# Layer 0 of a compressed interaction network: all seven parts in high and low halves, in rings of four

## The diff under test

All seven parts of a block from block 2 on are taken in halves, not four. The halves z0h and z0l stay at four slots each and become rings: part i writes slot i mod 4, and parts 4, 5 and 6 wait until TensorE has used parts 0, 1 and 2 of the same block. Part 6 comes last in place of part 5, the last part has 78 rows. The places of the parts (L0_AT), of the high halves of the pairs (ZH_AT, ZH_EARLY_AT), of the sum over d (SUM_AT), of the halves of x1 (HIGH_AT, LOW_AT) and of the scalars (SCALARS_AT) move in the queues of TensorE, ScalarE and VectorE, and GpSimd's low halves of parts 0, 1 and 6 are put into its queue. The split of w0 covers seven parts.

```diff
-L0_AT = {(0, 5): 0, (0, 7): 1, (0, 9): 2, (1, 1): 3, (1, 3): 4, (1, 5): 6, (1, 8): 5}
-L0_AT_FIRST = {(1, 6): 0, (1, 8): 1, (2, 0): 2, (2, 2): 3, (2, 4): 4, (2, 6): 6, (2, 8): 5}
+L0_AT = {(0, 6): [0], (0, 8): [1], (1, 2): [2], (1, 3): [3], (1, 7): [4], (2, 1): [5], (2, 3): [6]}
+L0_AT_FIRST = {(1, 6): [0], (1, 8): [1], (2, 0): [2], (2, 2): [3], (2, 4): [4], (2, 6): [5], (2, 8): [6]}
-SPLIT = [2, 3, 4, 5]
-L0_END = 5
+SPLIT = list(range(L0T))
+L0_END = 6
 NS = len(SPLIT)
-ZH_AT = {(0, 2): 3, (0, 4): 4, (1, 1): 5}
-ZH_EARLY_AT = {(3, 4): 2}
+HIGHS, LOWS = 4, 4
+ZH_AT = {(0, 0): 3, (0, 4): 4, (1, 2): 5, (1, 3): 6}
+ZH_EARLY_AT = {(2, 2): 0, (2, 5): 1, (3, 5): 2}
-SUM_AT, SUM_AT_FIRST = (2, 2), (3, 0)
-HIGH_AT = {(2, 4): 0, (3, 0): 1, (3, 2): 2}
+SUM_AT = (2, 0)
+SUM_AT_FIRST = (3, 0)
+HIGH_AT = {(2, 3): 0, (3, 1): 1, (3, 4): 2}
-LOW_AT = {(2, 3): 0, (3, 0): 1, (3, 1): 2}
+LOW_AT = {(2, 3): 0, (3, 1): 1, (3, 3): 2}
-SCALARS_AT = {(2, 2): 0, (2, 3): 1, (3, 1): 2}
+SCALARS_AT = {(2, 3): 0, (3, 1): 1, (3, 2): 2}
...
+def rows_of(k):
+    return F * len(range(SPT * k, min(SPT * k + SPT, SHIFTS)))
...
-        z0h = sb("z0h", [128, NS * COLS], F32R)
-        z0l = sb("z0l", [128, NS * COLS], F32R)
+        z0h = sb("z0h", [128, HIGHS * COLS], F32R)
+        z0l = sb("z0l", [128, LOWS * COLS], F32R)
...
+        def high_slot(i):
+            return z0h[0:rows_of(i), COLS * (i % HIGHS):COLS * (i % HIGHS) + COLS]
...
 # GpSimd, pair_low_part(b, k)
                 pool.wait_ge(z0h_ready, (b - 2) * NS + i + 1)
-                pool.tensor_tensor(z0l[0:ROWS, c], pairs[0:ROWS, k, :], z0h[0:ROWS, c].bitcast(F32),
+                pool.wait_ge(l0_steps, L0T * b + (SPLIT[i - LOWS] + 1 if i >= LOWS else 0))
+                pool.tensor_tensor(low_slot(i), pairs[0:rows_of(k), k, :], high_slot(i).bitcast(F32),
                                    ALU.subtract).then_inc(z0l_ready, 1)
...
 # GpSimd, block_of
                     pair_low_part(b + 1, 5)
+                    pair_low_part(b + 1, 6)
                 if gather_ahead:
                     gather(2)
...
                     gather(8)
                 if ahead2:
+                    pair_low_part(b + 2, 0)
+                    pair_low_part(b + 2, 1)
+                if gather_ahead:
+                    gather(9)
+                if ahead2:
                     pair_low_part(b + 2, 2)
-                if gather_ahead:
-                    gather(9)
...
 # ScalarE, pair_high_part(b, k)
                 act.wait_ge(z0_ready, (b - 1) * L0T + k + 1)
-                act.wait_ge(l0_steps, L0T * b)
-                act.activation(z0h[0:ROWS, c], pairs[0:ROWS, k, :], ACT.Copy).then_inc(z0h_ready, 1)
+                act.wait_ge(l0_steps, L0T * b + (SPLIT[i - HIGHS] + 1 if i >= HIGHS else 0))
+                act.activation(high_slot(i), pairs[0:rows_of(k), k, :], ACT.Copy).then_inc(z0h_ready, 1)
...
 # TensorE, layer0(b, k)
-                    pe.matmul(ps0[:, :], w0h[0:ROWS, w], z0h[0:ROWS, c], start=False, stop=False)
-                    pe.matmul(ps0[:, :], w0h[0:ROWS, w], z0l[0:ROWS, c], start=False, stop=False)
-                    pe.matmul(ps0[:, :], w0l[0:ROWS, w], z0h[0:ROWS, c], start=False, stop=(k == L0_END)).then_inc(l0_steps, 1)
+                    pe.matmul(ps0[:, :], w0h[0:rows_of(k), w], high_slot(i), start=(k == 0), stop=False)
+                    pe.matmul(ps0[:, :], w0h[0:rows_of(k), w], low_slot(i), start=False, stop=False)
+                    pe.matmul(ps0[:, :], w0l[0:rows_of(k), w], high_slot(i), start=False, stop=(k == L0_END)).then_inc(l0_steps, 1)
```

More of the change, by code:

```diff
@@ L58 @@
 assert all(p.count("a") == SLOTS and p.count("d") <= SLOTS for p in PATTERN)
-L0_AT = {(0, 5): 0, (0, 7): 1, (0, 9): 2, (1, 1): 3, (1, 3): 4, (1, 5): 6, (1, 8): 5}
-L0_AT_FIRST = {(1, 6): 0, (1, 8): 1, (2, 0): 2, (2, 2): 3, (2, 4): 4, (2, 6): 6, (2, 8): 5}
-TURN_AT, TURN_AT_FIRST = (0, 8), (1, 5)
+L0_AT = {(0, 6): [0], (0, 8): [1], (1, 2): [2], (1, 3): [3], (1, 7): [4], (2, 1): [5], (2, 3): [6]}
+L0_AT_FIRST = {(1, 6): [0], (1, 8): [1], (2, 0): [2], (2, 2): [3], (2, 4): [4], (2, 6): [5], (2, 8): [6]}
+TURN_AT = (0, 8)
+TURN_AT_FIRST = (1, 5)
 WARMING = 3
-SPLIT = [2, 3, 4, 5]
-L0_END = 5
+SPLIT = list(range(L0T))
+L0_END = 6
 NS = len(SPLIT)
-ZH_AT = {(0, 2): 3, (0, 4): 4, (1, 1): 5}
-ZH_EARLY_AT = {(3, 4): 2}
+HIGHS, LOWS = 4, 4
+ZH_AT = {(0, 0): 3, (0, 4): 4, (1, 2): 5, (1, 3): 6}
+ZH_EARLY_AT = {(2, 2): 0, (2, 5): 1, (3, 5): 2}
 assert sorted([*ZH_AT.values(), *ZH_EARLY_AT.values()]) == SPLIT
-SUM_AT, SUM_AT_FIRST = (2, 2), (3, 0)
-HIGH_AT = {(2, 4): 0, (3, 0): 1, (3, 2): 2}
+SUM_AT = (2, 0)
+SUM_AT_FIRST = (3, 0)
+HIGH_AT = {(2, 3): 0, (3, 1): 1, (3, 4): 2}
 HIGH_AT_FIRST = {(3, 2): 0, (3, 3): 1, (3, 5): 2}
-LOW_AT = {(2, 3): 0, (3, 0): 1, (3, 1): 2}
+LOW_AT = {(2, 3): 0, (3, 1): 1, (3, 3): 2}
 LOW_AT_FIRST = {(3, 1): 0, (3, 2): 1, (3, 3): 2}
-SCALARS_AT = {(2, 2): 0, (2, 3): 1, (3, 1): 2}
+SCALARS_AT = {(2, 3): 0, (3, 1): 1, (3, 2): 2}
 PIECES = [(0, 2), (2, 4), (4, L0T)]
@@ L172, in build, with low_slot @@
         y_sb = s0[0:1, :]
+        def high_slot(i):
+            return z0h[0:rows_of(i), COLS * (i % HIGHS):COLS * (i % HIGHS) + COLS]
+        def low_slot(i):
+            return z0l[0:rows_of(i), COLS * (i % LOWS):COLS * (i % LOWS) + COLS]
         def lanes(w, j):
@@ L357, in pair_low_part @@
                 pool.wait_ge(z0h_ready, (b - 2) * NS + i + 1)
-                c = slice(COLS * i, COLS * i + COLS)
-                pool.tensor_tensor(z0l[0:ROWS, c], pairs[0:ROWS, k, :], z0h[0:ROWS, c].bitcast(F32),
+                pool.wait_ge(l0_steps, L0T * b + (SPLIT[i - LOWS] + 1 if i >= LOWS else 0))
+                pool.tensor_tensor(low_slot(i), pairs[0:rows_of(k), k, :], high_slot(i).bitcast(F32),
                                    ALU.subtract).then_inc(z0l_ready, 1)
@@ L390, in first_block @@
                 gather_early(0, 9)
+                pair_low_part(2, 0)
+                pair_low_part(2, 1)
                 pair_low_part(2, 2)
@@ L438, in block_of @@
                 if ahead2:
-                    pair_low_part(b + 2, 2)
+                    pair_low_part(b + 2, 0)
+                    pair_low_part(b + 2, 1)
                 if gather_ahead:
                     gather(9)
+                if ahead2:
+                    pair_low_part(b + 2, 2)
             pool.wait_ge(ids_in, 16)
@@ L795, in block_of @@
                             l0_at = L0_AT_FIRST if starts(b) else L0_AT
-                            if (t, g) in l0_at:
-                                layer0(b + 1, l0_at[t, g])
+                            for k in l0_at.get((t, g), []):
+                                layer0(b + 1, k)
                             if (t, g) == (TURN_AT_FIRST if starts(b) else TURN_AT):
@@ L809, in _ @@
             turn_x0(0)
-            for k in [*(k for k in range(L0T) if k != L0_END), L0_END]:
+            for k in range(L0T):
                 layer0(0, k)
```

## The program it belongs to

```python
# e: (512, 39, 16), gathered from 39 tables by ids
x0 = xk = e                                     # B = 512, F0 = 39, D = 16
for W in [f0, f1, f2]:                          # (39*39, 128), (128*39, 128), (128*39, 128)
    z = einsum('bfd,bgd->bfgd', x0, xk)         # all products of two features
    xk = einsum('bpd,pm->bmd', z.reshape(b, f * g, d), W)
    outs.append(xk)
z = concatenate(outs, axis=1).sum(-1)           # the sum over d: (512, 384)
h = relu(concatenate([z, dense_ctx], 1) @ W_top1 + b_top1)
y = relu(h @ W_top2 + b_top2) @ W_top3
```

## The kernel as it stood

| | |
|---|---|
| time, median of 3 | 701.53 us (700.21 to 703.43) |
| the profiled execution | 700.51 us, span 698.7 us |
| TensorE matmul busy | 643.2 us (92%) |
| VectorE busy | 538.7 us (77%) |
| ScalarE busy | 518.5 us (74%) |
| GpSimd busy | 429.9 us (62%) |
| TensorE from 237 to 537 us | busy 289.95 of 300 us, granted clock 1.00 |
| two block starts, by the products into psg | 423.42 us and 460.72 us |

### Profiler output for the unedited kernel

One profiled execution on the slowest core, in us unless ns is written; L12 is line 12 of the kernel. 1 busy time (PEld: TensorE's weight loads), 2 busy tenths in 40 slices (PEclk: granted clock), 3 DMA queues, 4 the chain that ended last, 5 costly groups with the idle time before them and its releaser, 6 DMA issues. The chain is left out here.

```text
span 698.7 us, 11739 instructions
## 1 busy us (share of the span) xinstructions
PE 643.2 (92%) x2567; PEld 472.3 (68%) x2567; DVE 538.7 (77%) x1216; ACT 518.5 (74%) x1842; POOL 429.9 (62%) x416
## 2 busy tenths in 40 slices
PE   0578999999999999999999999999999999999988
PEld 0246777676767677777777676767676777776663
DVE  1426788888887979797988888888979797999880
ACT  1226688788797878787887888787878787888862
POOL 6876568686767676767678686767676534101330
PEclk9877999999999999999999999999999999999999
DMA  7551332231304040313131221313040320301000
GB/s 206 117 118 30 88 74 45 45 72 37 80 10 106 9 107 3 85 31 77 39 77 40 56 61 39 77 23 93 9 108 4 96 63 0 109 0 44 29 1 0
DMA packets 58221, 40.28 MB, mean 58 GB/s; under 512 B 36626, under 2 KB 41056, under 8 KB 58203
## 3 DMA queue, kind: packets, MB, share of 16 engines
q1 hardware_dynamic: 52376, 38.73, 22.1%
q0 software_dynamic: 5120, 1.29, 2.4%
q10 hardware_dynamic: 706, 0.06, 0.1%
HBM read 38.13 MB, written 1.94 MB: 57 GB/s over the span
## 5 line engine op out<-in xcount | busy, mean ns | idle before, releaser
L640 ACT ACTIVATE parts<-psa,x0c 128x128 f32<-128x128 f32 x1536 | 440.7, 431 | 94.6 <-PE psa L793 88.2
L532 DVE SCALAR_TENSOR_TENSOR parts<-psd,x0c,parts 128x128 f32<-128x128 f32 x960 | 266.0, 342 | 80.9 <-PE psd L793 64.1
L503 DVE TENSOR_REDUCE cur<-parts 128x64 f32<-128x1536 f32 x128 | 223.6, 1747 | 23.7 <-ACT parts L640 18.8
L789 PE MATMUL psa<-w1h,x1h 128*128 128x512 f32 x384 | 175.3, 457 | 5.9 <-issue 5.9
L793 PE MATMUL psa<-w1h,x1l 128*128 128x512 f32 x384 | 152.4, 397 | 0.0
L790 PE MATMUL psa<-w1l,x1h 128*128 128x512 f32 x384 | 152.2, 396 | 0.0
L359 POOL TENSOR_TENSOR z0l<-pairs,z0h 117x512 fp32r<-117x512 f32 x56 | 72.7, 1298 | 122.6 <-ACT z0h L596 122.4
L343 POOL DMA_INDIRECT emb<-tables,idx x130 | 126.7, 975 | 23.3 <-issue 19.8
L352 POOL TENSOR_TENSOR pairs<-x0t,pairs 117x512 f32<-117x512 f32 (+1 forms) x105 | 135.1, 1296 | 7.3 <-DMA x0t<-x_rows 6.6
L789 PE MATMUL psd<-w1h,x1h 128*128 128x512 f32 (+1 forms) x256 | 115.2, 450 | 12.1 <-DVE parts L532 12.1
L793 PE MATMUL psd<-w1h,x1l 128*128 128x512 f32 (+1 forms) x256 | 97.8, 382 | 0.0
(11 more groups left out here) (83 smaller groups left out, 524.5 us busy)
## 6 DMA issues: line engine op xcount, KB each, us to landing
pairs<-x_rows SPq DMA_DIRECT2D x113, 156.0 KB
pairs<-x_rows SPq DMA_DIRECT2D x30, 234.0 KB
x0t<-x_rows SPq DMA_DIRECT2D x16, 234.0 KB
emb<-tables,idx POOLq DMA_INDIRECT x130
x_rows<-emb SPq DMA_DIRECT2D x13, 72.0 KB
wt_sb<-w_top SPq DMA_DIRECT2D x1, 768.0 KB, 5.9
parts<-w SPq DMA_DIRECT2D x1, 704.0 KB, 4.9
x_rows<-emb SPq DMA_DIRECT2D x13, 40.0 KB
```

The costliest lines, as they stand in the source:

```text
L503: return dve.tensor_reduce(cur1[:, t % 2, first:end], terms[:, first:end, :, :], AX.XY, ALU.add)
L532: op = dve.scalar_tensor_tensor(acc, y[:, M * j:M * j + M], x0c[:, t, GF * g + j:GF * g + j + 1], acc, ALU.mult, ALU.add)
L640: op = act.activation(lanes(dst, j), y[:, M * j:M * j + M], ACT.Copy, scale=x0c[:, t, GF * g + j:GF * g + j + 1])
L789: pe.matmul(y[:, 0:n], hi, w1h[:, c], start=True, stop=False)
```

## A guess before measuring

TensorE was taken to bound the loop; 0.6 + 0.45 + 0.8, about 1.85 us a block, 26 us over 14 blocks, less a seventh and perhaps 0.5 us for w0, gave 679 us, range 669 to 696.

## On the chip

The changed kernel takes 669.44 us (median of four runs, 668.04 to 669.92), the kernel before beside it 701.25 us.

What follows compares the result with a forecast made beforehand.

Steps and rivals of the forecast that it cites:

- TensorE bounds the loop, and the order takes away its waits: In the long stretch TensorE is nearly always busy, a block taking about 37.3 us; the new order saves more than the halves.
- Three more parts in halves save about 0.6 us a block: Layer 0 on TensorE: three more parts in halves instead of plain f32 save 0.16 to 0.25 us each.
- the forecast's 0.95 us for an f32 part: TensorE's time for a plain f32 part of layer 0, some 0.95 us, against 0.70 us in halves.
- The waits, 0.45 us at part 0 and 0.8 us in the last tile: TensorE's wait for x1l at part 0 should go, and most of 0.8 us where VectorE and ScalarE come late.
- Part 0's wait goes because it stands one group later: TensorE, layer 0: moving part 0 one group later should remove its 0.45 us wait for low half x1l.
- A seventh taken off for waits that come back elsewhere: A seventh was deducted from the gain of about 26 us over 14 blocks for waits returning in other places.
- The cost of splitting more of w0: Preparing larger parts of w0 costs perhaps 0.5 us, once.
- The slow side, a circle of ScalarE, GpSimd and TensorE in rings of four, at 730 us: GpSimd's 3.9 us a block land on the circle, costing 29 us over 14 blocks; chance slower by over 0.5%: 0.09.

## Afterwards

### Why the prediction was right in its direction and too small

The main cause of the 31.8 us is the new order of the work in the engines' queues, not the halves. With the order alone, the three parts still plain f32, the kernel took 673.1 us, against 700.1 us before in the same job, and a block 35.27 us in place of 37.30 us, without a wait of TensorE. With seven parts in halves but the sum, the halves of x1, the scalars, part 0 and the late parts at or near their old places it took 690.0 us against 699.7 us, and a block 36.45 us. Both together give 34.77 us a block and 669.4 us.

**TensorE bounds the loop, and the order takes away its waits: right.** After the change TensorE is busy in 150.00 of 150.00 us, and the chain of work that ended last runs through TensorE alone from 237 to 537 us.

**Three more parts in halves save about 0.6 us a block: right, 0.50 us measured.** The order alone and the whole change differ by 35.27 − 34.77 = 0.50 us. An f32 part takes 0.87 us, three products in halves 0.70 us; the forecast's 0.95 us for an f32 part was read from one that had just waited and held a late restart. The Trainium skill, FP8 and Floating Point Precision, section TensorE Precision Notes, says that true FP32 makes four passes through the array; the trace agrees in size, with 0.87 us for an f32 part and 0.23 us for one product of halves, a ratio of 3.7.

**The waits, 0.45 us at part 0 and 0.8 us in the last tile: the mechanism was right, the size was the step that failed.** They were worth 0.67 and 1.33 us, 2.00 us a block in place of 1.25. The forecast had taken the idle time that the profile puts before an instruction (the idle column) and the busy time. This is how the last tile of the kernel before reads (timeline, all engines, whole rows picked out):

```profile
452.25 0.68 DVE L497 TENSOR_REDUCE s<-ps 128x512 f32 x1
...
453.01 0.28 ACT L611 ACTIVATE x1h<-ps 128x128 fp32r<-128x128 f32 x1 [0.75 <-issue]
...
454.36 1.75 DVE L503 TENSOR_REDUCE cur<-parts 128x64 f32<-128x1536 f32 x1 [0.46 <-ACT parts L640]
...
456.53 0.39 PE L793 MATMUL psa<-w1h,x1l 128*128 128x512 f32 x1
...
457.20 0.50 PE L789 MATMUL psd<-w1h,x1h 128*128 128x512 f32 x1 [0.28 <-DVE parts L532]
457.54 0.40 PE L790 MATMUL psd<-w1l,x1h 128*128 128x512 f32 x1
...
459.17 0.39 PE L793 MATMUL psa<-w1h,x1l 128*128 128x512 f32 x1
...
460.09 0.44 PE L789 MATMUL psd<-w1h,x1h 128*128 128x384 f32 x1 [0.53 <-DVE parts L532]
460.37 0.34 PE L790 MATMUL psd<-w1l,x1h 128*128 128x384 f32 x1
```

In a full stream the next product starts 0.23 us after the one before, though each has 0.39 us as its duration. So the start at 457.20 us is 457.20 − 456.53 − 0.23 = 0.44 us late, not 0.28, and the one at 460.09 us 0.69 us, not 0.53. Behind each, the next start is 0.1 us later than in the stream (0.34 for 0.23, 0.28 for 0.175). Together 1.33 us, where the idle column has 0.81. The Trainium skill, Perfetto Trace Analysis, section Tensor Engine Instruction, says that TensorE's end times are estimated, not observed. The Trainium skill, Perfetto Trace Analysis, says at its head that matmul busy time is a bad metric for how close a kernel is to roofline, because matmuls are pipelined. The trace agrees that busy time does not show every wait, with 0.25 us lost in a tile that the profile calls busy throughout (7.61 us, busy 7.61, with parts 5 and 6 back in the second tile).

The same rows show the mechanism. Layer 0 of the next block was complete by 444.1 us, but VectorE summed it over d at 452.25 us; the first high half of x1 waited 0.75 us for that, ScalarE's products came later, VectorE's reduction waited 0.46 us for them, and TensorE for VectorE. After the change the sum starts 0.8 us after the last part, still in the third tile, and ScalarE, which showed 0.75 us of idle time there, shows none before the high half:

```profile
427.59 0.68 DVE L517 TENSOR_REDUCE s<-ps 128x512 f32 x1
...
429.47 0.37 ACT L630 ACTIVATE x1h<-ps 128x128 fp32r<-128x128 f32 x1
```

**Why the late parts belong to it.** VectorE works 7.08 + 8.23 = 15.31 us in the third and last tile of the kernel before, while TensorE's own work there was 7.37 + 7.36 = 14.73 us. With 1.4 us of layer 0 in the third tile TensorE has 8.77 + 7.36 = 16.13 us of work beside 7.98 + 7.16 = 15.14 us of VectorE's. With parts 5 and 6 back in the second tile 0.70 us a block came back, with the places of the sum, the halves of x1 and the scalars put back 0.43 us, with these and part 0's place undone together 1.68 us. So the new places of these parts and the order inside VectorE's and ScalarE's queues are both needed. That the two sums of work decide is argued and not shown: with parts 5 and 6 back, VectorE's work in the two tiles was 7.23 + 7.49 = 14.72 us, no more than TensorE's, and TensorE still waited for VectorE's products.

**Part 0's wait goes because it stands one group later: right, but not the only cause.** In each run with part 0 one group later the first tile has no wait; with the sum, the halves of x1 and the scalars at their old places it still takes 9.17 us. But with part 0 alone put back only 0.29 of the 0.67 us returned. The rest fits the last low half of x1, which VectorE ends 4.6 us after the block's start and not 5.23 us. The cause of that stays open: with the sum, the halves of x1, the scalars and the parts' places undone together it still ended at 4.72 us.

**A seventh taken off for waits that come back elsewhere: wrong for the loop.** None came back in it. What the forecast did not have are two costs outside: block 0's last tile grew by 2.36 us, which used up the gain of block 1, so that 13 blocks gained and not 14, and the tail was 1.6 us longer in the profiled execution. The cost of splitting more of w0, taken as 0.5 us from no row (with it the forecast's terms come to 679.8 and not 679 us), does not show: layer 1 starts at 41.61 us, before at 42.36 us. That the total missed by no more than 9.6 us is partly luck: the loop saved 13 × 2.53 = 32.9 us where 14 × 1.85 us less a seventh, 22.2 us, were forecast, and the tail took some of it back.

**The slow side, a circle of ScalarE, GpSimd and TensorE in rings of four, at 730 us: did not happen.** GpSimd's three more low halves, 3.9 us a block, went into its idle time before the low halves, 64.5 us from 250 to 550 us before and 24.8 us after, and TensorE shows no wait for it.

### What to carry to other kernels

Compare, stage by stage, the pure work of the engine that sets the pace with the work of the engine behind it: where the second has as much or more, as here in the last two tiles, try to move work of the first into that stage, and put the second's tasks that others wait for early in its queue. Read a matmul's lateness from the distance of the starts against that of a full stream; the idle column had 0.81 of 1.33 us. Undo moves together as well as one by one: those that were worth 0.43, 0.70 and 0.29 us alone cost 1.68 us together.

### What the runs showed of the hardware that was not expected

In the tail, TensorE's granted clock fell although the rows show it busy throughout. The changed kernel, windows of TensorE's f32 products with W_top1 behind the last block:

```profile
610.00:612.00 2.00, 2.00 (x5) 0.57 (x4) 2.00 (x3) 0.57 (x1) 1.60 (x1) 1.00 0.03 8
612.00:614.00 2.00, 2.00 (x4) 1.16 (x4) 1.08 (x2) 0.41 (x1) 0.00 (x0) 0.55 0.19 53
614.00:616.00 2.00, 2.00 (x4) 0.48 (x2) 1.28 (x3) 1.97 (x5) 0.00 (x0) 0.60 0.60 209
```

The granted clock is 0.55 and 0.60 in two windows, near the lower of the two levels, 1.2 of 2.4 GHz, and 1.00 again from 616 us. From 95.1 us to the fall TensorE's rows show a single idle time, 0.32 us at 584.63 us. The tail takes 55.4 us in this and three other profiled executions with the dip (the order alone, parts 5 and 6 put back, part 0 put back: 55.3 to 55.4 us), and 53.8 us in the three without it, the kernel before among them; the tail's instructions are the same. The four have the sum, the halves of x1 and the scalars at their new places, the three at the old ones. Whether that is the cause, or chance in single executions, was not tested; so it is open whether the 1.6 us belong to the change.
